# A macaron block's routed FFN: sorted rows gathered by on-chip token lists with a ring of 11 pairs, and fronts rebuilt over four banks

## The diff under test

- GpSimd no longer scatters rows. The normalised rows are stored in order to `normal_x`. Every (token, choice) gets a sorted slot as before; the slot is parted into tile and row, each is made a one-hot table in bfloat16, and TensorE multiplies the tables (`find_tokens`, 2 times 16 matmuls into a 2 x 40 column result), which gives for each sorted row the number of its token plus one and its block. From that come `source`, what to gather, and `goal`, where the result goes. GpSimd then gathers 128 rows by an indirect transfer straight into SBUF, in a ring of 11 pairs: 8 lie in `xn`, 3 in a stage buffer. The rest of the 39 tiles are gathered within the routed loop, one after each pair's results.
- The blank writes, the marks and SyncE's loop of loads are gone.
- The x tiles are turned over four banks in place of two. In the first FFN statistics and factors are made by halves, and the constants and the first weights are loaded between the batches of x. In the second FFN the first normalisations and two turns lie within the attention's last tiles.
- The routing steps are spread over tiles 0 to 8 of the shared expert. The expert weights are split at tiles 7 to 14 in the first FFN and at 2, 7 and 9 to 14 in the second, before at 4, 5, 7, 8, 10, 11, 13 and 14 in both.
- The first routed pairs are turned, and the first `up` runs, among the last shared tiles. The weights of the two choices are computed after the routed loop. Some attention buffers change place.

```diff
--- before.py
+++ after.py
...
-assert BLANK_TILES * LOAD_ROUNDS == 2 * NP
 ROWS = NP * 2 * P
-RW = D + 2
+RING = 11
+WHOLE = 3.0 * 2 ** 22
...
@@ -105,6 +106,11 @@
 def out_bank(i):
     return i % 4 if i in LATE else 7
+def turn_bank(q):
+    return (4, 5, 0, 1)[q % 4]
...
@@ -131,7 +137,7 @@
 def build(nc, x_in, w_res, w_exp, bias_qk_in, bias_v_in, bias_o, masks, consts, out):
...
@@ -208,7 +221,8 @@
         ys = [sb(f"ys{n}", [P, 2, D], F32, e_ctx) for n in range(2)]
         e_ctx.close()
-        xs = [stage[n // 2][:, n % 2 * 2 * D:(n % 2 + 1) * 2 * D].rearrange("p (c d) -> p c d", c=2) for n in range(4)]
+        xs = [xn[:, 2 * n:2 * n + 2, :] for n in range(NT // 2)]
+        xs += [stage[1][:, 2 * D * n:2 * D * n + 2 * D].rearrange("p (c d) -> p c d", c=2) for n in range(RING - NT // 2)]
...
         AS["first_picks"] = sem("a_first_picks")
         AS["m_in"] = [sem(f"a_m_in{n}") for n in range(2)]
+        def gathered_by(f, p):
+            return 16 * sum(tiles_in(q) for g in range(f + 1) for q in range(p % RING, NP if g < f else p + 1, RING))
         Y_OUT = [16 * sum(tiles_in(p) for p in range(par, NP, 2)) for par in range(2)]
         block = ctx.enter_context(nc.Block())
         links = [0]
@@ -313,7 +336,8 @@
-        expert_split = (4, 5, 7, 8, 10, 11, 13, 14)
+        expert_split = ((7, 8, 9, 10, 11, 12, 13, 14), (2, 7, 9, 10, 11, 12, 13, 14))
+        TOKENS_AT = (6, 7)
...
+            for n in range(2, N_RES):
                 piece_dma(sp, n)
-            sp.wait_ge(blank_set, 3)
-            def write_blanks(f, first, tiles):
-                sp.dma_start(sorted_x[f][bass.ds(first * P, tiles * P), :].rearrange("(r q) d -> q r d", q=P),
-                             blank[:].unsqueeze(1).to_broadcast([P, tiles, RW])).then_inc(blanked[f], 16)
-            write_blanks(0, 0, 2 * NP)
             for f in range(2):
                 s = FS[f]
                 if f == 1:
...
                     piece_dma(sp, N_RES + f * E + e)
-                sp.wait_ge(s["scattered"], 32 * NT)
-                def load(p, n):
-                    sp.dma_start(xs[n], sorted_x[f][bass.ds(p * (2 * P), 2 * P), 0:D]
-                                 .rearrange("(c q) d -> q c d", q=P)).then_inc(s["xs_in"][n], 16)
-                sp.wait_ge(split_exp, 2 * E * (f + 1))
-                load(0, 0)
-                load(1, 1)
-                sp.dma_start(marks[:], sorted_x[f][:, D:RW].rearrange("(r q) d -> q r d", q=P))\
-                    .then_inc(s["marks_in"], 16)
-                load(2, 2)
-                load(3, 3)
                 if f == 0:
+                    sp.wait_ge(split_exp, 2 * E)
                     sp.dma_start(bias_qk[:], bias_qk_in).then_inc(bias_in, 16)
                     sp.dma_start(bias_v[:], bias_v_in).then_inc(bias_in, 16)
                     sp.dma_start(bo[:], bias_o).then_inc(bias_in, 16)
-                    sp.dma_start(oT[1][:, 3, :], masks).then_inc(bias_in, 16)
-                with sp.Fori(0, LOAD_ROUNDS) as m:
-                    i = 4 * m
-                    for n in range(4):
-                        sp.wait_ge(s["ext_ps"], i + n + 1)
-                        load(i + n + 4, n)
-                    if f == 0:
-                        write_blanks(1, m * BLANK_TILES, BLANK_TILES)
+                    sp.dma_start(mask_in[:], masks).then_inc(bias_in, 16)
                 def load_picks(g):
                     for k in range(2):
...
         @block.gpsimd
         def _(pool):
-            nc.gpsimd.memset(blank[:, 0:D], 0.0).then_inc(blank_set, 1)
-            nc.gpsimd.memset(blank[:, D + 1:RW], -1.0).then_inc(blank_set, 1)
+            def make_tables():
+                nc.gpsimd.tensor_copy(row_table[:], cst[:, C_ROW:C_ROW + P].unsqueeze(2).to_broadcast([P, P, NT]))\
+                    .then_inc(tables, 1)
+                nc.gpsimd.tensor_copy(tile_table[:], cst[:, C_TILE:C_TILE + 2 * NP].unsqueeze(1)
+                                      .to_broadcast([P, NT, 2 * NP])).then_inc(tables, 1)
             pool.wait_ge(cst_in, 16)
-            nc.gpsimd.tensor_scalar(blank[:, D:D + 1], cst[:, C_TOKEN:C_TOKEN + 1], float(T), None, ALU.add)\
-                .then_inc(blank_set, 1)
+            make_tables()
             for n in range(POOL_RES):
                 pool.wait_ge(split_hi, n + 1)
                 piece_lo(nc.gpsimd, n, 0, 1)
             for f in range(2):
                 s = FS[f]
-                pool.wait_ge(blanked[f], 16 * LOAD_ROUNDS if f else 16)
-                pool.wait_ge(s["xn_odd"], NT // 2)
-                for n, slot in enumerate((slot1, slot2)):
-                    pool.wait_ge(s["slots"], n + 1)
-                    for i in range(NT):
-                        pool.indirect_dma_start(
-                            out=sorted_x[f], out_offset=bass.IndirectOffsetOnAxis(ap=slot[:, i:i + 1], axis=0),
-                            in_=xn[:, i, :], in_offset=None).then_inc(s["scattered"], 16)
+                if f == 1:
+                    pool.wait_ge(AS["done"], NT)
+                    make_tables()
+                def gather(p, c):
+                    pool.indirect_dma_start(
+                        out=xs[p % RING][:, c, :], out_offset=None, in_=normal_x[f],
+                        in_offset=bass.IndirectOffsetOnAxis(ap=source[:, 2 * p + c:2 * p + c + 1], axis=0))\
+                        .then_inc(gathered[p % RING], 16)
+                pool.wait_ge(kept, 32 * (f + 1))
+                pool.wait_ge(s["xt_ps"], NT // 2)
                 pool.wait_ge(s["goals"], 1)
+                for p in range(RING):
+                    if p == NT // 2:
...
@@ -550,6 +569,10 @@
                             out=token_y,
                             out_offset=bass.IndirectOffsetOnAxis(ap=goal[:, 2 * p + c:2 * p + c + 1], axis=0),
                             in_=ys[p % 2][:, c, :], in_offset=None).then_inc(s["y_out"][p % 2], 16)
+                    if 2 * RING + p < MAX_TILES:
+                        q, c = divmod(2 * RING + p, 2)
+                        pool.wait_ge(s["ext_ps"], q - RING + 1)
+                        gather(q, c)
                 if f == 0:
...
+            def norm(i):
+                nc.scalar.activation(xn[:, i, :], x[:, i, :], ACT.Identity, bias=shift[:, i:i + 1],
+                                     scale=rstd[:, i:i + 1]).then_inc(FS[1]["xn_odd"], 1)
             deviations(FS[1], 0, LATE[0], 1)
-            for i in LATE:
+            act.wait_ge(FS[1]["xn"], 1)
+            norm(1)
+            for i, some in zip(LATE, ((), (2, 3), (4, 5), (6, 7, 8, 9, 10, 11))):
                 o_hi(i)
+                for j in some:
+                    norm(j)
         @block.scalar
...
+                    nc.scalar.activation(xn[:, i, :], x[:, i, :], ACT.Identity, bias=shift[:, i:i + 1],
+                                         scale=rstd[:, i:i + 1]).then_inc(FS[f]["xn_odd"], 1)
+                def keep_normal(half):
+                    act.wait_ge(s["xn"], (half + 1) * NT // 4 if f == 0 else 1 + 2 * half)
+                    act.wait_ge(s["xn_odd"], (half + 1) * NT // 4 if f == 0 else 7 + 6 * half)
+                    a, n = half * NT // 2, NT // 2
+                    act.dma_start(normal_x[f][a * P:(a + n) * P, :].rearrange("(i p) d -> p i d", p=P), xn[:, a:a + n, :])\
+                        .then_inc(kept, 16)
...
+                                         .rearrange("p (c k t) -> p c k t", c=2, k=KC), ACT.Copy).then_inc(s["xt_hi"], 1)
                 if f == 0:
-                    piece_hi(0)
-                act.wait_ge(s["xn"], 1)
-                norm_odd(0)
-                norm_odd(1)
+                    act.wait_ge(s["xn"], 1)
+                    norm(1)
+                    norm(3)
                 for q in range(NT // 2):
-                    act.wait_ge(s["xt_ps"], q + 1)
-                    nc.scalar.activation(xth[:, 2 * q:2 * q + 2, :, :], banks[:, q % 2, :]
-                                         .rearrange("p (c k t) -> p c k t", c=2, k=KC), ACT.Copy).then_inc(s["xt_hi"], 1)
-                    if q + 2 < NT // 2:
-                        norm_odd(q + 2)
+                    turned(q)
+                    if f == 0 and q == 1:
+                        deviations(s, NT // 2, NT, 2)
+                    if f == 0 and q + 2 < NT // 2:
+                        if q + 2 >= NT // 4:
+                            act.wait_ge(s["xn"], q + 3)
+                        norm(2 * q + 5)
                     if f == 1 and q == 1:
                         deviations(s, LATE[0], NT, 2)
+                    if f == 1 and q in (2, 3):
+                        act.wait_ge(s["xn"], q)
+                        norm(2 * q + 9)
+                    if q in (3, 6):
+                        keep_normal(q // 5)
                     if f == 0 and q in (1, 3, 6):
                         piece_hi({1: 1, 3: 2, 6: 3}[q])
...
@@ -735,11 +782,14 @@
                 h_hi(NP - 2)
                 silu(NP - 1)
```

(260 more changed lines are left out.)

193 lines of the change are left out of this document (81 added, 112 removed).

## The computation

```python
def ffn(h):                                   # 8 experts of width 176, top 2; shared width 352
    scores = sigmoid(xf @ gate_w.T)
    topk_w, topk_idx = top_k(scores, 2)
    topk_w = 2.5 * topk_w / (topk_w.sum(-1, keepdims=True) + 1e-20)
    shared = (silu(xf @ shared_wg.T) * (xf @ shared_wu.T)) @ shared_wd.T
    h = silu(einsum('td,efd->etf', xf, exp_wg)) * einsum('td,efd->etf', xf, exp_wu)
    all_out = einsum('etf,edf->etd', h, exp_wd)
    return shared + (topk_w[..., None] * all_out[topk_idx, arange(T)[:, None]]).sum(1)

x = x + 0.5 * ffn(layernorm(x))
x = x + attention(layernorm(x))               # 4 batches of 512, 16 heads of 16, causal, qkv and output biases
x = x + 0.5 * ffn(layernorm(x))
```

## Where the time went without the edit

| what | before |
|---|---|
| median of 3 runs | 645.2 us (643.36 to 646.84) |
| the profiled execution | 649.31 us, span 647.5 us |
| TensorE busy | 520.6 us (80%) |
| VectorE busy | 409.7 us (63%) |
| ScalarE busy | 268.2 us (41%) |
| GpSimd busy | 233.2 us (36%) |
| mean granted TensorE clock | 0.895 |
| HBM read, written | 34.27 MB, 31.34 MB |

### Its profile

The page is one execution under the profiler, slowest core; times in us unless marked ns, Lnnn a source line. Parts: engine busy times, 40 slices in busy tenths (PEclk is TensorE's granted clock), DMA queues, the critical chain, the costliest instruction groups (busy, mean ns, idle before and its releaser), DMA issues.

```text
span 647.5 us, 11327 instructions
## 1 busy us (share of the span) xinstructions
PE 520.6 (80%) x3970; PEld 429.2 (66%) x3970; DVE 409.7 (63%) x828; ACT 268.2 (41%) x432; POOL 233.2 (36%) x316
## 2 busy tenths in 40 slices
PE   0789978999934558979989979877889978999930
PEld 0489968999933436646666655445479977999930
DVE  5667754556538887566788675525567754556627
ACT  1754432333324125555465454442654432333310
POOL 0307751444443445334442222220007751444430
PEclk9999998999975757988999996877699998999975
DMA  6595756666436855275175270000105755443239
GB/s 233 164 296 176 212 150 162 196 200 200 159 125 214 105 76 76 45 81 87 15 100 75 28 100 2 4 0 6 73 1 158 219 151 116 127 127 110 79 121 326
DMA packets 63710, 79.26 MB, mean 122 GB/s; under 512 B 16428, under 2 KB 50156, under 8 KB 63660
## 3 DMA queue, kind: packets, MB, share of 16 engines
q1 hardware_dynamic: 54716, 57.79, 39.7%
q0 software_dynamic: 6816, 18.69, 7.9%
q10 hardware_dynamic: 2128, 2.10, 1.0%
HBM read 34.27 MB, written 31.34 MB: 101 GB/s over the span
## 4 chain that ended last, share of the span: by engine, by line
PE 38%; DVE 15%; POOL 5%; issue 4%; DMA 4%; ACT 3%; SPq 1%; DVEq 0%; POOLq 0%; ACTq 0%
PE banks L342 7%; PE banks L889 7%; PE banks L344 6%; PE banks L343 6%; POOL sorted_x L542 5%; DVE smax L1187 4%; PE banks L870 3%; PE banks L839 2%; DVE x L1350 2%; DVE x L1344 2%; PE banks L1080 2%; PE banks L1098 1%; DVE loT L1161 1%; DVE stats L1312 1%; DMA qst<-mT 1%
## 5 line engine op out<-in xcount | busy, mean ns | idle before, releaser
L1187 DVE TENSOR_REDUCE smax<-banks 128x2 f32<-128x1024 f32 (+2 forms) x80 | 96.3, 1217 | 33.6 <-PE banks L853 33.4
L549 POOL DMA_INDIRECT token_y<-ys,goal x78 | 74.8, 959 | 117.7 <-DVE ys L1548 106.1
L542 POOL DMA_INDIRECT sorted_x<-xn,slot x64 | 65.3, 1020 | 97.3 <-DVE slot L1453 78.4
L606 ACT ACTIVATE prob<-banks 128x1024 f32<-128x1024 f32 x80 | 80.1, 1026 | 34.6 <-PE banks L870 34.5
L487 POOL TENSOR_SCALAR_AFFINE_SELECT prob<-prob 128x256 f32<-128x256 f32 x96 | 36.8, 407 | 79.1 <-ACT prob L606 78.5
L342 PE MATMUL banks<-eh,exh 128*128 x156 | 54.6, 350 | 0.0
L870 PE MATMUL banks<-qst,kst 50*128 50x512 f32 (+3 forms) x256 | 41.3, 384 | 14.2 <-DVE smax L1187 11.1
L343 PE MATMUL banks<-el,exh 128*128 x156 | 51.1, 328 | 0.0
L344 PE MATMUL banks<-eh,exl 128*128 x156 | 51.1, 328 | 0.0
L889 PE MATMUL banks<-prob,v 128*32 128x128 f32 (+3 forms) x512 | 46.4, 511 | 3.3 <-issue 1.4
L342 PE MATMUL banks<-eh,ehh 128*128 x156 | 44.0, 282 | 4.1 <-DVE ehl L1541 4.1
(11 more groups left out here) (187 smaller groups left out, 1365.3 us busy)
## 6 DMA issues: line engine op xcount, KB each, us to landing
stage<-sorted_x SPq DMA_DIRECT2D x40, 256.0 KB, 3.0
stage<-w_exp SPq DMA_DIRECT2D x16, 608.0 KB, 4.9
sorted_x<-blank SPq DMA_DIRECT2D x1, 5160.0 KB, 22.5
sorted_x<-blank SPq DMA_DIRECT2D x4, 1290.0 KB, 7.3
qst<-hiT SPq DMA_DIRECT2D x32, 128.0 KB, 4.0
kst<-hiT SPq DMA_DIRECT2D x32, 128.0 KB, 6.0
eh<-token_y SPq DMA_DIRECT2D x8, 512.0 KB, 7.4
x<-x_in SPq DMA_DIRECT2D x4, 512.0 KB, 5.3
```

What stands on the lines that cost most here:

```text
L542: pool.indirect_dma_start(out=sorted_x[f], out_offset=bass.IndirectOffsetOnAxis(ap=slot[:, i:i + 1], axis=0), in_=xn[:, i, :], in_offset=N ...
L549: pool.indirect_dma_start(out=token_y, out_offset=bass.IndirectOffsetOnAxis(ap=goal[:, 2 * p + c:2 * p + c + 1], axis=0), in_=ys[p % 2][:, ...
L606: nc.scalar.activation(prob_all[:, (ROW_UNITS * g + u) % NPR, :, :], pair_of("score", g, u), ACT.Exp, scale=HD ** -0.5).then_inc(s["p"], 1)
L1187: nc.vector.tensor_reduce(dst, o, X, ALU.max).then_inc(s["mx"], 1)
```

## Timing with the edit

New time over old: 1.049, so slower.

The changed kernel takes 677.57 us (median of 4, 676.24 to 680.54) against 646.02 us for the kernel before (median of 4). The ratio is 1.049, 95% interval 1.045 to 1.052: 31.6 us slower, where 631 was forecast. The profiled execution has a span of 678.8 us at a mean clock of 0.893. Of the runs told of here one counts as slow, 1.9% above the fastest of its kernel: the 641.65 us of the kernel with a ring of 12 pairs, whose median is 632.3 us without it.

What follows compares the result with a forecast made beforehand. TensorE was taken to bound the kernel in the shared expert's tiles, leaving holes between stages to gain. Gains of 21 us less costs of about 8, up to 10, were netted as 14: 631 us, 8 in 10 between 618 and 642.

Steps and rivals of the forecast that it cites:

- the one on GpSimd in the routed loop: Routed loop: three GpSimd transfers a pair at about 1.27 us, 3.8 us against a pair of over 4, just hidden.
- strongest way to the other side: One-hot work and packed splits stall tiles 4 to 14, GpSimd paces routed loops: 650 us; slower given 0.06.
- The hand-overs: From shared expert to routed ones in each FFN: early gathers and interleaved turns remove TensorE's waits, 7 us saved each.
- The costs in the shared tiles: Per front: token-search matmuls 2 to 2.5 us, one-hot stalls 2, expert pieces 1; together about 8, up to 10.
- The fronts: Starts of both FFNs: first saves 3 us by statistics in halves, second 4 by early turns and four banks.

## Review

### Why the prediction was wrong

**The main cause.** The ring of 11 pairs runs out of lead, and the last three turns of each routed loop wait for gathers that are issued behind the results of pairs just finished. The loop turns two tiles a pair, and GpSimd gathers one after each pair's scatters. 22 of the 39 tiles are there at the start, so the lead shrinks by a tile a pair. The gather of pair 18's second tile is the one after the scatters of pair 15; pair 15's down runs at the end of TensorE's step for pair 16, and pair 18's turn is the first thing in the step for pair 17. From that down on come VectorE's copy (0.70 us), two scatter issues 1.29 us apart, and 3.6 us until the gather has landed: 7.2 us from the copy's start to the turn. The six gathers that TensorE waited for took 2.7 to 3.8 us from issue to landing. TensorE waits 1.94, 6.77 and 6.87 us in the first FFN and 1.60, 6.96 and 6.85 in the second, 31.0 us in all; in the first the clock over the 4 us after a wait is 0.50 to 0.57, and the last four pairs of a loop take 37.6 and 34.4 us in place of 15.2. That is 41.6 us, more than the whole loss of 31.6. With five of the gathers issued in GpSimd's idle time after the fill, and nothing else changed, the kernel took 638.2 us, 1.3% faster than before (interval 0.7 to 2.0%); with one ring slot more 634.2; with the gather put ahead of its step's two scatters 663.3, the waits of the first loop then 4.52 and 4.36 us.

**The step that failed** was the one on GpSimd in the routed loop. The prediction compared rates: three issues of 1.27 us, 3.8 us a pair, against over 4 us of TensorE, "just hidden". The rate was right. Up to pair 15 a pair took 4.25 us in the changed kernel's loops (4.20 before), and GpSimd mostly idled 0.6 to 0.8 us in each. But a rate that fits says nothing of when the last item comes. The prediction did not count which step's result the last gather stands behind and which turn asks for it, and so put at nothing what measured 41.6 us. Its strongest way to the other side was 650 us, by stalled shared tiles and by GpSimd pacing the routed loops. The shared tiles did stall, but by what the sum already held, and GpSimd set no pace; it came late at the end of each loop.

**The hand-overs** were put at 7 us saved each; they gave 9.8 and 9.1. Both parts count. With the gathers in time but turns and first `up` again after the last shared tile, the stretch from ScalarE's last shared silu to its first routed one is 9.7 us in the first FFN, against 15.0 before: 5.4 us come with rows that are there in time, 3.2 of them ahead of the first turn, and 2.2 behind it, where the granted clock is 1.00 in place of 0.50 to 0.61. The interleaving gives another 4.1, of which 1.0 is paid in the tile before.

**The costs in the shared tiles** were put at 2 to 2.5 us of matmuls, 2 us of stalls and 1 us of weight splits a front. Both fronts together that is 10 to 11 us, where the prediction wrote 8, up to 10; and 21 less 8 is 13, not the 14 of its net. The stretch from tile 0 to tile 15 grew by 5.9 and 3.6 us, 9.5 in all. So the size came out, but not the shares: tiles 0 to 9, in which the token search lies (and two of the eight weight splits, four before), grew by 1.3 us in each FFN, and tiles 9 to 15, with the packed weight splits and the interleaved turns, by 4.6 and 2.3. The matmuls of the search are as estimated, two groups of 16 a front at 1.2 us each. TensorE's timeline of the kernel after shows the first group, and VectorE's the table's comparison:

```profile
60.15 1.20 PE L1119 MATMUL banks<-tile_token,row_hot 128*128 128x80 bf16 x16
```

```profile
54.45 1.21 DVE L1553 TENSOR_TENSOR row_hot<-row_table,row_of 128x2048 bf16<-128x2048 bf16 x1
```

So the 1.21 us for 2048 columns is inside the forecast of 1 to 2. The Trainium skill ("VectorE: DVE Perf Modes", the section on the perf-mode tier table) has 1224 ns for a `tensor_tensor` of 2048 bf16 elements, against 2293 ns in fp32. The trace agrees for bf16, and no run here shows the fp32 time. The packed weight splits are the other part. ScalarE's copies of the expert weights waited for no load in the first FFN before; now 6 of the 8 do, and 4 of the 8 in the second FFN, as these two of the first:

```profile
77.06 1.22 ACT L355 ACTIVATE eh<-stage 128x1216 fp32r<-128x1216 f32 x1 [1.76 <-DMA stage<-w_exp]
80.66 1.22 ACT L355 ACTIVATE eh<-stage 128x1216 fp32r<-128x1216 f32 x1 [1.65 <-DMA stage<-w_exp]
```

There are two buffers, and each is loaded again only after ScalarE's copy of 1.2 us and VectorE's two halves of 0.8 us; in the first FFN the load then takes 3.8 to 5.4 us. Two tiles took 7.5 us there (tiles 10 to 12), where two took 6.7 before, and the stretch from tile 9 to tile 15 took 24.6 us in place of 20.0. No run took the splits or the token search away alone, so their shares rest on the traces.

**The fronts.** The first was put at 3 us saved and cost 1.1: the first turn started at 11.3 us in place of 15.2, but the next ones waited for VectorE and ScalarE, whose statistics of the second half stand between them, and the first shared silu came at 36.3 us against 35.2. The second was put at 4 us; from the attention's last copy of its output to the first shared silu it took 30.4 us against 32.2 before, 1.8 less.

**The sum.** The hand-overs gave 18.9 us for the 14 forecast, and the second front 1.8 for 4. The first front took 1.1 us where 3 were to be saved, the shared tiles took 9.5, and the rest of the loops and the end 1.9, which had no term. That makes 8.2 us net without the late gathers, where 14 was forecast, and with five gathers ahead the kernel was 7.1 us faster than the one before beside it (638.2 against 645.4). The forecast fell by the last four pairs of each loop, which its sum did not have. Its other terms were 6 us off together, and that they were no further off is luck: 4.9 us too little for the hand-overs stand against 6.3 too much for the fronts.

**The clock** added to the loss. After the waits of 6.77 and 6.87 us the granted clock was 0.50 for 4 us, the lower level of 1.2 GHz, and the second loop's waits of 6.96 and 6.85 us were followed by 0.50 as well. The Trainium skill ("TensorE: Matmul & The Clock Gate", the section on HAM oscillation) tells of a kernel in which each wait for a transfer leaves the next group of matmuls cold. The trace agrees for the four long waits. The short ones went both ways: after 1.94 us the clock was 0.57 over 4 us, after 1.60 us it was 1.00. Of the 22.4 us lost in the first loop 6.8 are not waits, of the 19.2 in the second 3.8.

### What to carry to other kernels

For a ring that is filled once and then refilled more slowly than it is drained, write down for the last few items which step issues the fetch, which step asks for it, and what the fetch stands behind; the average rate of the engine that fetches can fit with room to spare while the last items come more than a whole step late (6.8 us here, at 4.25 us a step). Refill in the idle time before the consumer's first result, as soon as the first slots are free (39.3 us here), or at least keep fetches ahead of stores in each step (14.3 us). When a new stage shows a loss, lay milestones of both kernels side by side first: here two stretches of four pairs held all of it, and the gains at the hand-overs were hidden behind them.

### What was not expected of the hardware

A wait of only 1.94 us on TensorE, after a loop that had run at 1.00 throughout, was followed by a granted clock of 0.57 over the next 4 us, and the products of `up` took 0.49 us in place of 0.32; a wait of 1.60 us at the same place of the second loop was followed by 1.00. From the end of the fill on GpSimd's indirect transfers kept a pitch of 1.25 to 1.30 us from start to start where none waited, whether they gathered or scattered, and the six gathers of 128 rows of 1 KB that TensorE waited for landed 2.7 to 3.8 us after their issue. The attention, the same program in the three kernels with gathers in time, took between 248.9 and 254.7 us in their profiled executions, a spread larger than several of the differences one would like to measure.
